# First unit's turned rows and router sums moved into the down projections' bank, with more idle matmuls and a new order

**Profiler page.** One profiled execution on the slowest core, in us unless ns is written; L12 is line 12 of the kernel. 1 busy time (PEld: TensorE's weight loads), 2 busy tenths in 40 slices (PEclk: granted clock), 3 DMA queues, 4 the chain that ended last, 5 costly groups with the idle time before them and its releaser, 6 DMA issues.

```text
span 213.9 us, 3884 instructions; the slowest of 8 cores (207.9 to 213.9 us)
## 1 busy us (share of the span) xinstructions
PE 187.1 (87%) x1356; PEld 136.0 (64%) x1356; DVE 163.7 (77%) x447; ACT 112.4 (53%) x234; POOL 38.8 (18%) x43
## 2 busy tenths in 40 slices
PE   0872999864899999989999999999999999977984
PEld 0861875343666766656768777667887778755661
DVE  4889960499953999686999998508698868999874
ACT  3549565821488128764295365975353324444641
POOL 7436594751000000020001100100110110120201
PEclk9999555695579999999999999999999999999999
DMA  6796889625680005350200000000100000000001
GB/s 118 176 265 190 254 217 285 148 69 211 190 368 3 0 0 162 85 110 1 48 3 2 0 0 9 2 0 23 31 0 3 0 2 2 3 0 0 25 25 49
DMA packets 10138, 16.45 MB, mean 77 GB/s; under 512 B 2024, under 2 KB 7560, under 8 KB 9864
## 3 DMA queue, kind: packets, MB, share of 16 engines
q1 hardware_dynamic: 8856, 14.64, 23.6%
q10 hardware_dynamic: 1264, 1.57, 2.7%
HBM read 12.44 MB, written 2.88 MB: 72 GB/s over the span
## 4 chain that ended last, share of the span: by engine, by line
PE 63%; DVE 20%; DMA 5%; ACT 5%; issue 3%; POOL 2%; SPq 1%; ACTq 0%; DVEq 0%
PE GU L1298 21%; PE Y L1318 11%; PE OD L1249 8%; DVE mneg L868 6%; PE GU L1306 4%; PE S L1225 3%; DMA late<-in_w 3%; DMA late<-in_w_gu 2%; PE Y L1143 2%; PE S L1193 2%; PE S L1348 1%; ACT kmask L727 1%; DVE late L1080 1%; PE S L1367 1%; DVE late L1028 1%
## 5 line engine op out<-in xcount | busy, mean ns | idle before, releaser
L1298 PE MATMUL GU<-wgu_h,yT_split 128*128 128x512 f32 (+1 forms) x144 | 53.8, 423 | 0.6 <-ACT work L693 0.5
L1318 PE MATMUL Y<-wd,work 128*128 128x256 f32 x136 | 34.4, 381 | 0.0
L647 ACT ACTIVATE E<-S 128x1024 f32<-128x1024 f32 x30 | 29.5, 1027 | 7.5 <-PE S L1225 3.3
L1298 PEld LDWEIGHTS GU<-wgu_h,yT_split 128*128 128x128 f32 x144 | 27.6, 196 | 7.5 <-issue 0.8
L868 DVE TENSOR_REDUCE mneg<-S 128x4 f32<-128x1024 f32 x26 | 30.9, 1218 | 0.3
L1298 PE MATMUL GU<-wgu_l,yT_split 128*128 128x512 f32 (+1 forms) x72 | 28.3, 393 | 0.0
L684 ACT ACTIVATE work<-GU 128x256 f32<-128x256 f32 (+1 forms) x36 | 13.2, 373 | 28.2 <-PE GU L1298 28.1
L945 DVE SCALAR_TENSOR_TENSOR work<-work,GU 128x256 f32<-128x256 f32 (+1 forms) x36 | 14.5, 402 | 17.4 <-ACT work L684 17.2
L1318 PEld LDWEIGHTS Y<-wd,work 128*128 128x128 f32 x136 | 24.1, 192 | 2.6
L569 POOL TENSOR_TENSOR wgu_l<-late,wgu_h 128x1024 fp32r<-128x1024 f32 (+1 forms) x9 | 20.3, 2277 | 13.0 <-ACT wgu_h L605 13.0
L693 ACT COPY work<-GU 128x256 f32<-128x256 f32 (+1 forms) x36 | 13.0, 362 | 14.4 <-PE GU L1306 14.4
(11 more groups left out here) (209 smaller groups left out, 327.6 us busy)
## 6 DMA issues: line engine op xcount, KB each, us to landing
late<-in_w_gu SPq DMA_DIRECT2D x8, 512.0 KB, 6.4
wd<-in_w_d SPq DMA_DIRECT2D x1, 2176.0 KB, 8.5
aug<-rows SPq DMA_DIRECT2D x8, 192.0 KB
late<-in_w SPq DMA_DIRECT2D x1, 1408.0 KB, 6.0
rows<-xs SPq DMA_DIRECT2D x4, 256.0 KB, 4.2
aug<-rows ACTq DMA_DIRECT2D x4, 192.0 KB
taken<-od_sb SPq DMA_DIRECT2D x24, 32.0 KB, 1.9
late<-in_w SPq DMA_DIRECT2D x1, 640.0 KB, 5.7
```

The source lines that it names most:

```text
L647: act.activation(E[m % 2][:, g0:g0 + 2, :, :].rearrange("p a b c -> p a (b c)"), score_buffer(u, "X", k)[:, :, :], ACT.Exp, scale=float(DH ...
L1298: ins = pe.matmul(GU[m % 2][:, 0:width], b[:, c, :], a[:, at:at + width], start=(i == 0), stop=(i == len(parts) - 1))
L1318: ins = pe.matmul(Y[:, 0:L], hT[m % 3][:, i * P:(i + 1) * P], wd[:, e, :], start=(e == 0), stop=(e == NX - 1))
```

**Starting point.**

| what | before |
|---|---|
| time, median of 2 runs | 217.18 us |
| the profiled execution's own time | 216.04 us |
| its span, core 4 (the slowest) | 213.9 us |
| spans of all cores | 207.9 to 213.9 us |
| TensorE matmul busy, core 4 | 187.1 us (87%) |
| VectorE busy | 163.7 us (77%) |
| ScalarE busy | 112.4 us (53%) |
| GpSimd busy | 38.8 us (18%) |
| mean granted clock of TensorE, core 4 | 0.920 |

**Reference program.**

```python
x = x + cross_attention_0(layernorm(x), ctx, ctx) * gamma     # 8 heads over the 64 rows of D, softmax over 256 keys
x = x + moe(layernorm(x))          # router: sigmoid(y @ gate_w.T), top 4 of 16 experts, and one shared expert
x = x + cross_attention_1(layernorm(x), ctx, ctx)             # projections of 64x64, 8 heads over the 256 columns
x = x + bitlinear_ffn(x)           # rmsnorm, 8-bit rounded rows, ternary w1, w2 (704x256) and w3
```

**Modification.** Unit 0's router steps 1 and 3 (turned rows and logits) write to bank Y instead of a buffer of the score ring, so the ring has two users fewer and the buffers behind them turn by other numbers. All five engines' lists are new. On TensorE 29 idle matmuls stand ahead of `0G0`, where 14 stood; six each stand now ahead of `0H4` and ahead of `0H6`, one and seven on either side of `1K0`, and between `0X0` and `0V2` three, where five stood. Two stand behind `0G0` ahead of `0T0`, besides `0W20`. `0E0` now stands ahead of `2H0`, not behind it.

```diff
@@ the order of TensorE (the other four lists are reordered as well) @@
     "PE": """
-    0O0 0O1 0K0 0W0 0H0 0C2 1C2 0W42 0H2 0H4 0H6 0W3 1K0 0W35 0W30 0W5 0W4 0M0 0W46 0W37 0X0 0W32 0W36 0W43 0W39 0X2
-    0V0 0X4 0V1 0X6 0W33 0V2 1H0 0V3 1H2 0G0 0W31 0W40 2K0 1H4 1H6 0R1 0R3 1M0 2H0 0E0 0E1 1X0 0W41 0W38 0T0 0W20
-    0S0 0T1 1X2 0E2 1V0 1X4 0E3 0T2 0Z0 2H2 0E4 0Z1 2H4 0T3 0Z2 0E5 2H6 0T4 1V1 0E6 2M0 0Z3 1X6 0T5 0Z4 1V2 1V3 2X0
-    0T6 0E7 0E8 2X2 2V0 0T7 0Z5 2X4 0T8 0Z6 0Z7 0Z8 2X6 2V1 2V2 0C3 1R1 0C4 1R3 2V3 3H0 1E0 1E1 0C6 2C2 1T0 0C7 1E2
-    1T1 1E3 1T2 1Z0 3K0 0C10 1E4 3H2 1T3 1Z1 1E5 1Z2 3H4 1T4 1Z3 1E6 1T5 2R1 1Z4 3H6 1E7 2R3 1T6 1Z5 1E8 1T7 1Z6 3M0
...
+    0O0 0O1 0W0 0W48 0K0 0H0 0C2 1C2 0H2 0W49 0W60 0W44 0W50 0W35 0W31 0H4 0W47 0W53 0W39 0W55 0W45 0W43 0H6 0W57
+    1K0 0W38 0W61 0W51 0W58 0W54 0W40 0W42 0M0 0W56 0X0 0W33 0W46 0W41 0X2 0V0 0X4 0V1 0X6 0V2 1H0 0W52 0W59 0V3 1H2
+    0W37 0G0 1H4 1H6 2K0 0R1 0R3 1M0 0E0 2H0 0E1 1X0 0W36 0W32 0T0 0W20 0T1 1X2 1V0 0E2 1X4 0E3 0S0 0T2 2H2 0Z0 0E4
+    0Z1 2H4 0T3 0Z2 0E5 2H6 0T4 1V1 0E6 2M0 0Z3 1X6 0Z4 0T5 1V2 1V3 2X0 0T6 0E7 0E8 2X2 2V0 0T7 0Z5 2X4 0T8 0Z6 0Z7
+    0Z8 2X6 2V1 2V2 0C3 1R1 0C4 1R3 2V3 3H0 1E0 1E1 1T0 0C6 1E2 0C7 1T1 2C2 1T2 1E3 0C10 1Z0 3K0 1E4 3H2 1T3 1Z1 1E5
...
@@ -100,11 +101,11 @@
 C_RING, D_RING = (2, 3, 4, 6, 7, 10), (11, 12, 14, 24, 25)
 
 
-def buffers_of(stage, k):
+def buffers_of(u, stage, k):
 
     if stage in "HX":
         return 2
-    return int(stage in "OKMGS" or stage == "R" and k in (1, 3) or stage == "C" and k in C_RING
+    return int(stage in "OKMGS" or stage == "R" and u > 0 and k in (1, 3) or stage == "C" and k in C_RING
                or stage == "D" and k in D_RING)
 
 
@@ -115,7 +116,7 @@
     for u, stage, k in steps:
         if (u, stage, k) == (0, "E", 0):
             lent = False
-        for step in range(k, k + buffers_of(stage, k)):
+        for step in range(k, k + buffers_of(u, stage, k)):
             buffer = turn % (3 if lent else 2)
             users[(u, stage, step)] = buffer, held[buffer]
             held[buffer] = (u, stage, step)
@@ -425,6 +426,8 @@
             return [(signal.sem, signal.at(*place)) for signal, *place in s]
 
         def score_buffer(u, stage, k):
+            if (u, stage) == (0, "R"):
+                return Y[:, :].rearrange("p (o n) -> p o n", o=1)
             return S_all[score_user[(u, stage, k)][0]]
 
         def run(eng, handlers):
@@ -1143,6 +1146,8 @@
                 pe.matmul(idle, ones[:, :], ones[:, :], start=True, stop=True)
 
             def score_turn(u, stage, k):
+                if (u, stage) == (0, "R"):
+                    return score_buffer(u, stage, k)
                 before = score_user[(u, stage, k)][1]
                 if RING and before is not None:
                     for sem, value in score_read(*before):
```

More of the change, by code:

```diff
@@ L50 @@
     "SP": """
-    0N0 0N1 3N1 2N0 0L0 1N1 1N0 2N1 0I1 3N0 0L1 0L3 0L4 0L2 0L5 0L6 2A2 0L7 2A3 0L8 0I0 2P0 0L10 0L11 1M0 0L9 2M0
-    3A2 3A3 1G0 3P0 2G0 3M0 3G0 0D25 1D25 2D25 3D25
+    0N0 0N1 1N0 0L0 1N1 0I1 2N0 0L1 2N1 3N0 0L2 0L3 0L5 3N1 0L4 0L6 0L7 0L8 2A2 2A3 0I0 2P0 0L10 0L11 1M0 0L9 3A2
+    2M0 3A3 1G0 3P0 2G0 3M0 3G0 0D25 1D25 2D25 3D25
     """,
     "POOL": """
-    0I0 0I1 0A0 0U0 0I2 1A0 0U1 0U2 0I3 2A0 3A0 0U3 0U4 0U5 0U6 0U7 0U8 0R0 0C0 1R0 2R0 0D2 1C0 0D17 3R0 2C0 1D2 2D2
-    1D17 3C0 3D2 2D17 3D17
+    0I0 0I1 0A0 0U0 1A0 0I2 0U1 0I3 0U2 0U3 2A0 3A0 0U4 0U5 0U6 0U7 0U8 0R0 0C0 1R0 2R0 0D2 1C0 3R0 2C0 1D2 0D17 2D2
@@ L57 @@
+    1D17 3C0 2D17 3D2 3D17
     """,
     "ACT": """
[L59 to L62, removed]
@@ L63 @@
-    3X0 3X1 2E2 0D16 2T1 3X2 3X3 2T2 2E3 3X4 3X5 2T3 3X6 3X7 1C3 2E4 2E5 3G0 0D28 1C5 2T4 2T5 1C6 2E6 3C2 2T6 2E7
-    2E8 3R2 2T7 3R3 2T8 3E0 3E1 3T0 3T1 3E2 3E3 3T2 0D24 3E4 2C3 3T3 3T4 3E5 2C5 3E6 2C6 3T5 1D11 3T6 3E7 3E8 1D12
-    1D14 3T7 3T8 1D16 1D28 2D11 2D12 3C3 2D14 2D16 2D28 3C5 3C6 1D24 2D24 3D11 3D12 3D14 3D16 3D28 3D24
+    0A2 0A3 0U0 0O0 1A2 0K0 1A3 0U1 1P0 0C2 1C2 0U2 0U3 1P1 2A2 1K0 0U4 0U5 1P2 2A3 0X0 0X1 0X2 0X3 0X4 0X5 0X6 0U6
+    0X7 0U7 0G0 3A2 0U8 0R2 2K0 0R3 0Q0 0E0 0Q1 0E1 1X0 1X1 0T0 1X2 1X3 3A3 0T1 0E2 1X4 1X5 0E3 0T2 0E4 0T3 0E5 0T4
@@ new lines @@
+    0E6 1X6 1X7 0T5 1G0 2X0 0T6 2X1 0E7 0E8 2X2 2X3 0T7 2X4 0T8 2X5 2X6 2X7 0C3 1R2 1R3 2G0 0C5 1E0 1T0 0C6 1E1 1E2
+    1T1 2C2 1T2 1E3 3K0 1E4 1T3 0Q3 1T4 1E5 0Q4 1T5 1E6 2R2 2R3 1T6 1E7 0Q5 1T7 0D11 1E8 0D12 0D14 1T8 2E0 2T0 2E1
+    3X0 3X1 2T1 2E2 0D16 3X2 3X3 2T2 2E3 1C3 3X4 3X5 2T3 2E4 3X6 3X7 2E5 3G0 2T4 1C5 2T5 2E6 1C6 2T6 3C2 2E7 2E8
+    0D28 3R2 2T7 3R3 2T8 3E0 3E1 3T0 3T1 3E2 0D24 3E3 3T2 2C3 3E4 3T3 3E5 3T4 2C5 3E6 3T5 2C6 1D11 3E7 3T6 1D12 3E8
+    1D14 3T7 1D16 3T8 1D28 2D11 2D12 3C3 2D14 2D16 2D28 3C5 3C6 1D24 2D24 3D11 3D12 3D14 3D16 3D28 3D24
@@ L66 @@
     """,
     "DVE": """
[L68 to L77, removed]
@@ L78 @@
-    3D3 3D4 3D5 3D7 3D8 1D25 2D20 3D6 3D9 3D13 3D15 3D16 2D23 3D28 3D18 3D19 3D21 3D22 3D26 3D27 2D25 3D17 3D20 3D23
-    3D25
+    0A0 0I1 0A1 0A2 1A0 0A3 0I0 0I4 0O1 1A2 1A1 0H0 0I3 2A0 0H1 0I5 1A3 0H2 0H3 0H4 0H5 0H6 0H7 2A2 0M0 2A1 3A0 0I2
+    2A3 1H0 1H1 1H2 1H3 0F0 1H4 0R0 1H5 0R1 1H6 1H7 0Q0 0R2 0R4 3A2 1M0 0R5 0R6 2H0 2H1 0E0 0Y0 0E1 0Y1 3A1 0E2 3A3
+    0Y2 0S0 0E3 2H2 2H3 0Y3 0E4 2H4 2H5 0Y4 2H6 2H7 0E5 2M0 0E6 0Y5 0Y6 0Q3 0Q4 0E7 0Y7 0E8 0Y8 0Q5 1F0 0J0 0C0 1R0
+    0C1 1R1 1R2 0C4 1R4 1R5 3H0 1E0 1Y0 3H1 1R6 1E1 0C6 1Y1 1E2 0C7 1Y2 0C9 2F0 2R0 1E3 0C10 1Y3 2R1 1E4 3H2 1Y4 3H3
@@ new lines @@
+    0D0 1E5 3H4 1Y5 3H5 1E6 0D3 0D4 3H6 1Y6 3H7 1E7 0D5 1Y7 0D7 0D8 2R2 2R4 2R5 3M0 0D6 1E8 0D9 1Y8 0D12 0D10 0D14
+    2R6 0D13 0D15 2E0 2Y0 1J0 2E1 2Y1 1C0 2E2 2Y2 1C1 2E3 2Y3 2E4 2E5 0D16 2Y4 2Y5 1C4 2E6 1C6 2Y6 0D28 3F0 3R0 1C7
+    2E7 3R1 2E8 2Y7 2Y8 0D17 1C9 3R2 3R4 0D18 0D19 3R5 0D21 3R6 3E0 3Y0 0D22 3E1 0D26 0D27 1C10 2J0 3Y1 2C0 3E2 2C1
+    3Y2 3E3 1D0 3Y3 3E4 1D3 3Y4 2C4 0D20 1D4 3E5 1D5 3Y5 1D7 3E6 1D8 2C6 3Y6 2C7 1D6 1D9 2C9 3E7 2C10 3Y7 2D0 1D10
+    1D12 2D3 3E8 2D4 3Y8 1D13 1D14 2D5 1D15 1D16 2D7 1D17 2D8 1D28 0D23 1D18 1D19 2D6 3J0 2D9 3C0 2D10 1D21 2D12 3C1
@@ L80 @@
+    2D13 1D22 1D26 2D16 2D14 2D15 3C4 2D17 2D28 2D18 2D19 0D25 2D21 3C6 1D27 2D22 3C7 2D26 1D20 2D27 3C10 3D0 3D3
+    2D20 3D4 1D23 3D5 3D7 3D8 2D23 1D25 3D6 3D9 3D13 3D15 3D16 3D28 3D18 3D19 3D21 3D22 3D26 3D27 3D17 2D25 3D20
+    3D23 3D25
     """,
     "PE": """
-    0O0 0O1 0K0 0W0 0H0 0C2 1C2 0W42 0H2 0H4 0H6 0W3 1K0 0W35 0W30 0W5 0W4 0M0 0W46 0W37 0X0 0W32 0W36 0W43 0W39 0X2
-    0V0 0X4 0V1 0X6 0W33 0V2 1H0 0V3 1H2 0G0 0W31 0W40 2K0 1H4 1H6 0R1 0R3 1M0 2H0 0E0 0E1 1X0 0W41 0W38 0T0 0W20
@@ L84 @@
-    0S0 0T1 1X2 0E2 1V0 1X4 0E3 0T2 0Z0 2H2 0E4 0Z1 2H4 0T3 0Z2 0E5 2H6 0T4 1V1 0E6 2M0 0Z3 1X6 0T5 0Z4 1V2 1V3 2X0
-    0T6 0E7 0E8 2X2 2V0 0T7 0Z5 2X4 0T8 0Z6 0Z7 0Z8 2X6 2V1 2V2 0C3 1R1 0C4 1R3 2V3 3H0 1E0 1E1 0C6 2C2 1T0 0C7 1E2
-    1T1 1E3 1T2 1Z0 3K0 0C10 1E4 3H2 1T3 1Z1 1E5 1Z2 3H4 1T4 1Z3 1E6 1T5 2R1 1Z4 3H6 1E7 2R3 1T6 1Z5 1E8 1T7 1Z6 3M0
-    0D11 2E0 0D12 0D14 1T8 1Z7 2E1 3X0 2T0 1Z8 2E2 2T1 3X2 3V0 2T2 2E3 3X4 2Z0 2E4 2T3 3V1 3X6 2E5 1C3 3V2 3V3 1C4
-    2T4 2T5 2Z1 2Z2 2Z3 1C6 2E6 3C2 1C7 2T6 2Z4 2E7 2Z5 2E8 2T7 3R1 2Z6 3R3 2T8 3E0 3E1 2Z7 3T0 2Z8 3T1 3E2 3Z0 3E3
@@ L89 @@
-    3T2 0D24 1C10 3E4 2C3 3T3 3Z1 2C4 3T4 3Z2 3E5 3E6 2C6 3Z3 3T5 1D11 2C7 3T6 3E7 2C10 3E8 1D12 1D14 3Z4 3T7 3Z5
-    3T8 3Z6 3Z7 3Z8 2D11 3W0 2D12 3C3 2D14 3C4 0D25 3W34 3C6 3W31 3W42 3C7 3C9 3C8 1D24 3W36 2D24 1D25 3W33 3D11
-    3W40 3W30 3D12 3D14 3W39 3W41 3W20 3W37 3W38 2D25 3W32 3W35 3D24 3D25
+    0O0 0O1 0W0 0W48 0K0 0H0 0C2 1C2 0H2 0W49 0W60 0W44 0W50 0W35 0W31 0H4 0W47 0W53 0W39 0W55 0W45 0W43 0H6 0W57
+    1K0 0W38 0W61 0W51 0W58 0W54 0W40 0W42 0M0 0W56 0X0 0W33 0W46 0W41 0X2 0V0 0X4 0V1 0X6 0V2 1H0 0W52 0W59 0V3 1H2
@@ new lines @@
+    0W37 0G0 1H4 1H6 2K0 0R1 0R3 1M0 0E0 2H0 0E1 1X0 0W36 0W32 0T0 0W20 0T1 1X2 1V0 0E2 1X4 0E3 0S0 0T2 2H2 0Z0 0E4
+    0Z1 2H4 0T3 0Z2 0E5 2H6 0T4 1V1 0E6 2M0 0Z3 1X6 0Z4 0T5 1V2 1V3 2X0 0T6 0E7 0E8 2X2 2V0 0T7 0Z5 2X4 0T8 0Z6 0Z7
+    0Z8 2X6 2V1 2V2 0C3 1R1 0C4 1R3 2V3 3H0 1E0 1E1 1T0 0C6 1E2 0C7 1T1 2C2 1T2 1E3 0C10 1Z0 3K0 1E4 3H2 1T3 1Z1 1E5
+    1T4 1Z2 3H4 1Z3 1E6 1T5 2R1 1Z4 3H6 1E7 2R3 1T6 1Z5 1E8 1T7 1Z6 3M0 0D11 2E0 0D12 0D14 1T8 1Z7 1Z8 2E1 2T0 3X0
+    2E2 2T1 2Z0 3X2 2E3 2T2 1C3 3V0 3X4 2E4 2T3 3V1 3X6 2E5 3V2 3V3 1C4 2T4 2Z1 2T5 2Z2 2Z3 2E6 1C6 3C2 1C7 2T6 2Z4
@@ L92 @@
+    2E7 2E8 2Z5 3R1 2Z6 2T7 2T8 3R3 1C10 3E0 3E1 2Z7 3T0 2Z8 3E2 3T1 0D24 3Z0 3E3 2C3 3T2 3Z1 3E4 3T3 2C4 3E5 3T4
+    3Z2 3E6 2C6 3T5 3Z3 2C7 1D11 3E7 3T6 2C10 1D12 3E8 3T7 3Z4 1D14 3Z5 3T8 3Z6 3Z7 3Z8 2D11 3W0 3W30 2D12 3C3 2D14
+    3C4 0D25 3W41 3W38 3C6 3C7 3C9 3C8 1D24 2D24 1D25 3W35 3D11 3W33 3D12 3D14 3W31 3W36 3W20 2D25 3W34 3W42 3D24
+    3D25
     """,
```

**Outcome.** New time over old: 1.0197, so slower.

The changed kernel takes 220.77 us (median of 11 runs, 219.67 to 221.84) where the kernel before takes 217.04 us (10 runs): a ratio of 1.0197, with a 95% interval of 1.0157 to 1.0237: slower, clear of the noise, by about 2%. The profiled execution took 219.45 us, its slowest core 217.6 us. Ratios here leave disturbed runs out, so they need not be the quotient of two medians, and where the two differ the ratio counts.

The account below looks back on a forecast made before the run. Up to the first unit's quotients it took TensorE's granted clock as the bound; the slowest core going from 213.9 to about 209.7 us gave 217.2 - 4.2 = 213.0 us, range 210.0 to 217.0 us.

Parts of the forecast that it names:

- The idle matmuls hold the clock, so 4 to 5 us come off the slowest core: Score matmuls before the first unit's quotients: filling two gaps holds TensorE's clock; core 4 loses about 5 us less, 25-41 us.
- Nearly all of an early gain reaches the end: From the quotients to the end: TensorE is almost without a gap later, so nearly all of about 5 us carries through.
- The turned rows in the other bank save little: First unit's turned rows in bank Y: little saved, since they wait for the rows y, not for a buffer.
- The first expert moves under 1 us earlier: First expert placed ahead of two score matmuls: starts under 1 us earlier, with no work removed.
- The new order behind 60 us is neutral within 1 us: Engines' new order behind 60 us: taken as neutral within 1 us.
- The forecast's other side: Before the quotients: clock still falls, added idle matmuls run at half speed ahead of scores, costing two or three us; 219.5 us.

**Why the prediction was wrong.**

**The main cause of the outcome** is one step of VectorE's new order, which the forecast took for neutral. The clearing of w3's tail, a 0.27 us instruction, moved behind the last maxima of unit 1, and the 704 KB load of w3 waits for it. The load was then issued 0.5 us ahead of the first expert and not 3.2 us. With this one step put ahead of the last two maxima the changed kernel took 216.31 us, a ratio of 0.9996 to the kernel before, where the change as made took 220.77 us (1.0197). With only this step moved late in the kernel before, that kernel took 219.67 us (1.0180, with a wide interval of 1.0062 to 1.0298). The mean span of the eight cores, over all executions but those far outside the rest, says the same: 211.3 us before, 213.5 in the changed kernel, 211.6 with the clearing early, and 213.4 in the kernel before with the clearing late. Of the 7.8 us between the forecast (213.0) and the measured time this step is 4.5 us; the other 3.3 us are the gain that did not come.

**"The idle matmuls hold the clock, so 4 to 5 us come off the slowest core."** This step failed first. They do fill the two gaps between the score matmuls, and in the changed kernel the clock passes 20 us at its upper level on seven of eight cores. But with the idle matmuls alone the kernel took 215.88 us, a ratio of 0.9968 with an interval of 0.9930 to 1.0006, and not 213. Of the 4.2 us forecast about 0.7 us (0.32% of 217) came, and zero is within the interval. The fall of the clock moved from near 20 us to near 29 us on seven of eight cores; the slowest had been busy for 3.70 and 2.49 us of the two 4 us stretches from 20 us. In the changed kernel a core whose clock holds meets a second limit, the transfer of unit 1's rows: seven of eight cores wait 0.5 to 3.3 us for it, and on four of them the clock falls during that wait or within 1.6 us behind it. Two of the eight keep the full clock up to the quotients, which start at 40.3 us on average, against 39.0 before, in one execution of each kernel. The forecast also read two idle matmuls in a row of the profile that shows one: six take 1.60 us and not 1.2. They fit the gaps all the same, so nothing hangs on it.

**"Nearly all of an early gain reaches the end."** This step held, but there was no gain for it to carry. In the kernel before, core 3 starts the quotients 5.0 us ahead of core 4 (37.7 against 42.7) and ends 6.0 us ahead. From the first down projection to the end every core takes 145.8 to 145.9 us before, and 145.3 to 145.4 after. What was missing is the early gain: the rows land at 34 to 38 us in the changed kernel, and the forecast had looked at TensorE alone between 25 and 41 us.

**"The turned rows in the other bank save little."** Right as far as the change goes. But the bank is not free by itself: with the old order it cost 1.3% (219.35 us), since the buffers behind it turn by other numbers and the first expert waits 3.4 us for scores in its bank. In the new order the expert stands ahead of these scores and doesn't wait.

**"The first expert moves under 1 us earlier."** Right in kind, a little small. From the quotients to the first expert it takes 11.7 to 12.2 us, against 13.0 and more before, so 1.3 us less on most cores; the pair of score matmuls that now comes behind it is 0.80 us of that, and those 0.80 us come back in the next stretch.

**"The new order behind 60 us is neutral within 1 us."** This term, put at nothing, is the one that made the kernel slower. It was right from the first down projection on: 145.3 us from there to the end, against 145.9. It failed in the 12 us ahead of that, where the forecast had not looked at what each moved step releases. That stretch grew from 12.3 to 15.2 us on average, of which 1.3 us is work that was moved into it. On the slowest core it took 18.2 us: TensorE paused 1.08 us for the maxima's transfer, issued 1.8 us behind the load of w3, and 1.15 us for work behind ScalarE, which had stood 3.99 us for w3. In the second pause the clock fell, and over the six microseconds from 64 us it was 0.55, with TensorE busy in all of them. With the clearing early these pauses and this fall are gone; the longest wait left there is 0.8 us, for the down projections' weights.

**How the pauses become 4 us** is only partly settled. With ScalarE's reading of w3 moved later and the load still late, the kernel took 1.0089 times the kernel before, so about half of the loss came back; TensorE still waited up to 1.9 us for the maxima on the slowest cores. With the maxima sent ahead of the load and ScalarE's reading later still, TensorE paused near 70 us instead, 0.8 us behind ScalarE and 0.9 us for the down projections' weights, the clock fell there on five of eight cores, and the kernel took 220.81 us. No run took away every pause and left the load late. Nor does a pause always cost the clock: core 4 of the changed kernel paused 0.7 and 1.0 us and kept it. The loss is thus, as far as these traces show, pauses of 1 to 2 us, and on some cores the clock at half for 3 to 7 us behind them; the slowest core, which sets the time, is one that has both.

**The forecast's other side** was that the clock falls all the same and the idle matmuls run at half speed, for 219.5 us. The time is near that, but by luck, since the reason is another: the idle matmuls alone cost nothing.

The Trainium skill, "TensorE: Matmul & The Clock Gate", section "HAM oscillation — how this bites in real kernels", tells that a wait for a transfer can drop TensorE's clock so that the matmuls behind it start slow. The traces agree: with ScalarE's reading moved later, TensorE waited 1.8 us for the maxima on the slowest core, and the six microseconds of busy TensorE from 64 us ran at a granted clock of 0.50. The waits of the page's example are about 3 to 5 us, longer than this one, and not every such wait costs the clock: another core of the same execution waited 1.4 us and kept it.

**What to carry to other kernels.**

In a new order read first what each moved step releases, and not how long it takes: here a 0.27 us clearing holds back a 704 KB load that two other transfers and an engine stand behind, and its place was worth 4.5 us. Before booking a gain from a faster stretch, find what arrives next from elsewhere (here the rows of the next unit, which on seven of eight cores land 0.5 to 3.3 us after TensorE is ready for them) and cap the gain there. A buffer taken out of a ring gives every later user another buffer, so it is to be judged together with its order: alone it cost 1.3%, with a new order and the clearing early nothing.

**What the runs showed of the hardware that was not expected.**

The clock can stay low in a stretch that TensorE fills. With the idle matmuls alone it fell near 29 us on the slowest core, whose TensorE had been busy for 3.70 and 2.49 us in the 4 us stretches from 20 and 24 us; it then stayed at 0.50 from 32 to 36 us, a stretch of score and value matmuls with 4.00 us busy of 4.00. In the kernel before core 4 likewise worked at 0.50 from 28 to 36 us without a gap. Which cores this hits changes from execution to execution: core 4 of the changed kernel took 208.9 us at a mean clock of 0.970 in one and 218.4 us at 0.926 in another. A change that only makes the low clock rarer on each core should therefore help the slowest of eight little; no run here measured that by itself.
